# A fused decoder layer: the first group's projection placed ahead of the context's, and group 2 projected from fp32

**Profiler page.** One profiled execution on the slowest core, in us unless ns is written; L12 is line 12 of the kernel. 1 busy time (PEld: TensorE's weight loads), 2 busy tenths in 40 slices (PEclk: granted clock), 3 DMA queues, 4 the chain that ended last, 5 costly groups with the idle time before them and its releaser, 6 DMA issues.

```text
span 122.8 us, 1844 instructions; the slowest of 8 cores (113.1 to 122.8 us)
## 1 busy us (share of the span) xinstructions
PE 115.3 (94%) x543; PEld 86.7 (71%) x543; DVE 90.2 (73%) x164; ACT 91.0 (74%) x285; POOL 59.6 (49%) x66
## 2 busy tenths in 40 slices
PE   6999999999999999999999999999999999999350
PEld 6763566588588688588688769875895888987220
DVE  0099684659969976959989978969759975737451
ACT  4027998697988998889998979779755896667401
POOL 6401978960493089594424072074723354069600
PEclk9999888888888888888888888888888888888755
DMA  2999462546793599931300000000000000000001
GB/s 76 199 292 321 161 234 111 179 101 105 182 304 131 228 366 331 356 132 53 120 0 0 0 0 5 0 0 0 0 3 0 0 0 0 5 3 0 0 0 43
DMA packets 3548, 12.41 MB, mean 101 GB/s; under 512 B 426, under 2 KB 594, under 8 KB 3410
## 3 DMA queue, kind: packets, MB, share of 16 engines
q1 hardware_dynamic: 3538, 12.29, 31.8%
HBM read 12.13 MB, written 0.16 MB: 100 GB/s over the span
## 4 chain that ended last, share of the span: by engine, by line
PE 85%; POOL 3%; POOLq 3%; DVE 3%; ACT 3%; issue 1%; DVEq 0%
PE PA L1385 16%; PE PC L1429 14%; PE PA L1490 14%; PE PD L1470 12%; PE PD L1453 6%; PE PB L1407 4%; PE PD L1350 3%; PE PA L1374 3%; POOL softplus L460 3%; POOLq L71 3%; PE PA L1362 3%; PE PB L1415 2%; PE PD L1465 2%; PE PB L1565 2%; PE PC L1355 2%; PE PD L1507 1%
## 5 line engine op out<-in xcount | busy, mean ns | idle before, releaser
L987 DVE TENSOR_TENSOR_SCAN st<-dA,dBu 128x1024 f32<-128x1024 f32 x8 | 19.2, 2395 | 0.1
L623 ACT ACTIVATE probs<-PC,nbias,rinv 128x256 f32<-128x256 f32 x32 | 17.7, 564 | 2.0 <-DVE nbias L951 1.2
L1429 PE MATMUL PC<-kT,qT 128*128 128x256 f32 x64 | 18.5, 440 | 0.0
L1490 PE MATMUL PA<-wo_sb,attnT 128*128 128x256 f32 x64 | 17.9, 437 | 0.0
L1429 PEld LDWEIGHTS PC<-kT,qT 128*128 128x128 f32 x64 | 13.8, 222 | 4.9 <-issue 2.5
L506 POOL TENSOR_TENSOR y_acc<-y_acc,prod 128x512 f32<-128x512 f32 x6 | 10.6, 1772 | 13.6 <-DVE prod L998 13.6
L496 POOL TENSOR_SCALAR probs<-probs,rsinv 128x256 f32<-128x256 f32 x24 | 12.1, 518 | 9.1 <-DVE rsinv L1101 9.1
L1470 PE MATMUL PD<-pT,qkv 128*128 128x512 f32 x28 | 15.9, 699 | 0.0
L1490 PEld LDWEIGHTS PA<-wo_sb,attnT 128*128 128x128 f32 x64 | 13.9, 223 | 2.8 <-issue 0.6
L562 ACT ACTIVATE square<-qkv 128x128 bf16<-128x128 f32 x48 | 14.2, 298 | 0.4 <-DVE qkv L904 0.2
L638 ACT ACTIVATE dA<-dt,A 128x255 f32<-128x255 f32 x32 | 13.9, 502 | 0.0
(11 more groups left out here) (170 smaller groups left out, 227.3 us busy)
## 6 DMA issues: line engine op xcount, KB each, us to landing
w_sb<-in_w_qkvT SPq DMA_DIRECT2D x7, 512.0 KB, 7.7
b_all<-b_scratch SPq DMA_DIRECT2D x4, 512.0 KB, 9.0
wo_sb<-in_w_oT SPq DMA_DIRECT2D x1, 2048.0 KB, 20.1
c_all<-c_scratch SPq DMA_DIRECT2D x4, 256.0 KB, 10.2
w_sb<-in_c_fc SPq DMA_DIRECT2D x2, 512.0 KB, 18.5
w_sb<-in_c_projT SPq DMA_DIRECT2D x2, 512.0 KB, 5.1
xw<-in_x_w_first SPq DMA_DIRECT2D x2, 384.0 KB, 5.9
par<-in_params_ctx SPq DMA_DIRECT2D x1, 322.5 KB, 3.4
```

The source lines that it names most:

```text
L623: last = nc.scalar.activation(probs[:, s % 2, t, j], PC[:, t, j * L:(j + 1) * L], ACT.Exp, bias=nbias[:, s % 2, k:k + 1], scale=rinv[:, s ...
L987: nc.vector.tensor_tensor_scan(st[:, :, :].rearrange("p n l -> p (n l)"), dA[:, k % 2].rearrange("p n l -> p (n l)"), dBu[:, k % 2].rearra ...
L1429: nc.tensor.matmul(PC[:, t, j * L:(j + 1) * L], qT[:, j * L + t * P:j * L + (t + 1) * P], kT[:, :], start=(j == 0), stop=False, skip_group ...
L1490: last = nc.tensor.matmul(PA[:, t, 0:HID], attnT[:, h, tokens], wo_sb[:, h], start=False, stop=(h == HEADS - 1), skip_group_check=True)
```

**Starting point.**

| core 5, the slowest of the profiled execution | |
|---|---|
| time of the profiled execution | 124.57 us |
| span of core 5 (of all cores) | 122.8 us (113.1 to 122.8) |
| mean granted clock of cores 2 to 5 / of cores 0, 1, 6, 7 | 0.81 to 0.82 / 0.97 to 0.98 |
| TensorE (PE) busy | 115.3 us (94%) |
| VectorE (DVE), ScalarE (ACT), GpSimd (POOL) busy | 90.2, 91.0, 59.6 us |
| chain that ended last, share of TensorE | 85% |

**Computes.**

```python
# attention, B=4, L=256, 16 query heads, 8 key/value heads of 128
q = x @ Wq.T;  k = x @ Wk.T;  v = x @ Wv.T
q, k = rms_norm(q, q_norm_w), rms_norm(k, k_norm_w)
probs = softmax(where(mask, -inf, q @ k.T * scale))
x = layernorm(x + (probs @ v) @ Wo.T)
# state-space branch on the context
c = silu(causal_conv(ctx @ in_proj.T) + conv_b)
dt_low, Bm, Cm = split(x_proj @ c);  dt = softplus(dt_proj @ dt_low + dt_b)
state = state * exp(dt * A) + (dt * c) * Bm      # a scan over the 256 tokens
y = (state . Cm + D * c) * silu(x)
x = layernorm(x + y)
# feed-forward with ternary weights and 8-bit squared relu
x = layernorm(x + quantized_relu2(x @ ternary(c_fc)) @ ternary(c_proj))
```

**Change tried.** The two loads of `xw` are issued ahead of the load of `par`. TensorE projects group 0 before the context, with 20 and 10 multiplications of zeros in place of 30 and 12. `WHOLE` goes from 2 to 3, so that group 2 is projected from fp32 as well and the first split weights are those of group 3. The orders of GpSimd, ScalarE and VectorE are changed to go with it.

```diff
--- before.py
+++ after.py
@@ -35,10 +35,10 @@
 
 RING = 4
 
-WARM_UP = (30, 12)
+WARM_UP = (20, 10)
 FILL = (30, 6, 8, 20)
 
-WHOLE = 2
+WHOLE = 3
 
 SPLIT = range(WHOLE, KV_HEADS)
 
@@ -386,10 +386,10 @@
 
         @block.sync
         def _(sp):
-            sp.dma_start(par[:, :], params_ctx).then_inc(par_in, 16)
-
             for c in range(HC):
                 sp.dma_start(xw[:, c], x_w_first[c]).then_inc(first_in[c], 16)
+
+            sp.dma_start(par[:, :], params_ctx).then_inc(par_in, 16)
 
             def load_weights(g):
 
@@ -507,12 +507,10 @@
                     .then_inc(y_added, 1)
 
             centring()
+            last_identity()
             split_first(0)
+            pool.wait_ge(u_ready, DC)
             split_first(1)
-            last_identity()
-            high_weights(3)
-            pool.wait_ge(u_ready, DC)
-            low_weights(3)
             high_weights(4)
             low_weights(4)
             normalize(0, 0)
@@ -763,20 +761,20 @@
                                      PA[:, 1, :].bitcast(f16)[:, 0:FF // 2], ACT.Copy, bias=-COUNT)\
                     .then_inc(act_qT_ready[0], 1)
 
-            high_xT()
             take_qkv(0)
             squares(0, 0)
             squares(0, 1)
             log_norms(0)
             inverse_norms(0)
+            high_xT()
+            take_qkv(1)
+            squares(1, 0)
+            take_qT(0)
             silu_decay()
             silu_log1p()
-            take_qkv(1)
+            squares(1, 1)
+            silu_sigmoid()
             exp_A()
-            squares(1, 0)
-            take_qT(0)
-            silu_sigmoid()
-            squares(1, 1)
             log_norms(1)
             inverse_norms(1)
             take_qkv(2)
@@ -1201,22 +1199,22 @@
             def apply_x3():
                 apply(2, 0, x3, slice(0, HID))
 
+            take_qkv(0)
             norm_weights()
             add_tap(0, 0)
             add_tap(1, 0)
             add_tap(0, 1)
             add_tap(0, 2)
+            take_k(0)
             add_tap(0, 3)
             add_tap(1, 1)
             add_tap(1, 2)
             add_tap(1, 3)
             silu_magnitude()
-            take_qkv(0)
+            take_kT(0)
+            take_qkv(1)
             low_xT()
-            take_k(0)
-            take_qkv(1)
             silu_exponent()
-            take_kT(0)
             silu(0)
             silu(1)
             row_max(0)
@@ -1568,9 +1566,9 @@
 
             pe.wait_ge(warm_ready, 1)
             keep_warm(WARM_UP[0])
+            project_first()
             project_context()
             keep_warm(WARM_UP[1])
-            project_first()
             project(1, 0)
             project(1, 1)
             pe.wait_ge(const_ready, 3)
```

**Effect.** Run time went down by 5.3%.

The changed kernel takes 118.2 us (median of 4 runs, 117.75 to 118.51); the kernel before took 125.0 us (median of 4, 124.36 to 125.63). The ratio is 0.947, with a 95% interval of 0.939 to 0.954: 5% faster, where 125.8 us was forecast.

The account below looks back on a forecast made before the run. The prediction took TensorE on the slowest cores to bound the kernel. It added +1.1 us for group 2, 0 for the start and +0.1 us for VectorE stalls, +1.2 us in all, to reach 125.8 us, between 124.3 and 127.3 us.

Parts of the forecast that it names:

- TensorE bounds the slowest cores: On the slowest cores TensorE runs without a gap to about 100 us, so time added there reaches the end in full.
- The one alternative in which the fall moved: Group 0 at full speed from 4.7 us (-0.7 us), clock falling some 3 us later (-0.6 us): 124.5 us in all.
- Group 2 from fp32: Projecting group 2 on TensorE takes 4.3 us instead of 3.16 us at a granted clock of 0.81: about +1.1 us.
- The start: Loads, group 0, context and zeros: group 1 starts between 9.9 and 11.5 us instead of 10.63 us; taken as 0.
- The loads: At the kernel's start, 384 KB of xw needs about 4.0 us and is there near 4.7 us.
- The half speed: Group 0 may run partly at half speed, given fewer multiplications of zeros and a gap before xw lands.
- Stalls on VectorE: VectorE gets the context some 4 us later; u and the first row maxima come just about in time: +0.1 us.
- The sum: Whole kernel: +1.1 us for group 2, 0 for the start, +0.1 us for VectorE, together +1.2 us, so 125.8 us.

**Why the prediction was wrong.**

The main cause of the 5% is the granted clock. In the kernel before, in 21 of 22 executions, two to eight of the cores fell from a granted clock of 1.00 to 0.81 (near 12.5 us in the one that was traced) and stayed there as long as TensorE had dense work, and they set the time: in one and the same execution, with the same program, those cores took 121.8 to 122.8 us and the others 113.1 to 113.9 us. The changed kernel keeps all eight cores at 1.00, and its slowest takes 116.3 us.

What spares the clock lies in the new start: with it alone, and group 2 split as before, the kernel took 118.13 us without a fall in four executions. In that start group 0 follows a shorter warm-up with a gap behind it and runs partly at 1.2 GHz: 5.04 to 6.74 us in place of 3.65 to 4.00 us. With nothing but the warm-up of the changed kernel lengthened from 20 to 42 multiplications of zeros, so that group 0 ran at or near full speed, the kernel took 125.73 us, with the fall in every execution. With the order of the kernel before kept and only its start delayed, so that group 0 began at 1.2 GHz and about 2 us later, it took 118.2 to 118.5 us in three of four executions, where the kernel before beside it escaped the fall in one of seven. With only 8 multiplications of zeros in the kernel before, which left a gap but had group 0 soon at full speed (3.74 to 4.94 us), some pair fell in all five executions.

That the short warm-up of the new start spares the clock is thus shown by a single edit. That it does so through the slower group 0 fits all of these runs, but no edit changed the speed of group 0 without the zeros or the gap, so this part is argued.

Point by point:

- **TensorE bounds the slowest cores, so TensorE time added arrives at the end in full.** About right for cores at a clock of 0.81, but the step that failed lies in it: the sum took these cores' fall to 0.81 as given, priced group 2 at that clock, and gave the change's effect on the fall no term. The one alternative in which the fall moved put it 3 us later, for 0.6 us. The table of cores gave the real price before the change was made: the same program 9 us shorter on four of the cores.
- **Group 2 from fp32, +1.1 us at the lower clock.** About right where that clock holds: with group 2 alone changed, the executions with a fall had a median of 125.44 us, against 124.75 us for the kernel before beside them, +0.7 us. At the full clock it cost nothing: the new start with group 2 split took 118.13 us, with group 2 from fp32 118.2 us, and the cores that kept their clock, over all executions, had a median span of 115.65 us with it split and 115.05 us with it from fp32. With the old start it was 113.45 us with group 2 split and 113.15 us with group 2 from fp32. Why it costs nothing there was not looked into.
- **The start, between -0.7 and +0.9 us.** The loads came as estimated: group 0 could begin with them at 3.6 to 4.5 us, estimated 4.7 us. The estimate counted only the first of the two 384 KB loads of xw; the second cost nothing: on core 6 the weight loads of group 0 followed one another at 0.85 us across it. The half speed was named as a risk and came true on every core. Group 1 began 0.2 to 0.7 us later than before on six cores, 1.9 us later on the slowest (12.17 us) and 2.2 us on core 4, so the range held on six cores and was too small for two. In the whole span of a core that kept its clock the new start alone cost 2.2 us (115.65 against 113.45 us), where 0 was in the sum. It was priced by its own duration only, as a loss, when its effect on the clock was the gain.
- **Stalls on VectorE, +0.1 us.** Nothing of size. On core 0 the matmuls of the low-rank step began at the same moment in both kernels, though group 1 had begun 0.65 us later. First the kernel before, then the changed one:

```profile
20.51 1.06 PE L1499 MATMUL PD<-u,par 128*40 128x256 f32 x4
```

```profile
20.51 1.06 PE L1497 MATMUL PD<-u,par 128*40 128x256 f32 x4
```

- **The sum, +1.2 us.** On cores that keep their clock the change costs about that much: their median went from 113.6 to 114.5 us in the two traced executions, and from 113.45 to 115.05 us over all, +1.6 us. That this is near the sum is luck, as the terms are not those of the sum: the start cost 2.2 us in place of 0, and group 2 nothing in place of 1.1 us. The single execution of the kernel before without a fall took 116.15 us, 2 us less than the changed kernel. The gain is that the fall of the slowest cores is gone, about 9 us, less 2.4 us by which the slowest core that keeps its clock became longer (113.9 to 116.3 us): 6.5 us of span.

The other explanations fell. Fewer split products: group 2 alone changed nothing, and the fall comes before group 2. The order and the break between groups 0 and 1: present in the variant with 42 multiplications of zeros, which fell in every execution. The DMA traffic beside the matmuls: with the later loads held as well, a core fell at 10.3 us whose DMA engines were idle from 8 to 11 us, and after the late start a pair fell at 15.8 and 16.0 us with the DMA engines of both its cores idle since 14.5 us. What stays open is what makes the clock fall. Six traced executions had both pairs that fell and pairs that did not. In four of them those that fell were the ones whose group 0 ran faster, but not in that of the kernel before nor in that with group 2 alone changed.

The Trainium skill, page "TensorE: Matmul & The Clock Gate", section "Seeing it yourself", tells of a peak-current limiter that takes a whole die to 13/16 of the clock once three of its cores run dense matmuls, and holds it while the load lasts. The level agrees with the 0.81 of these traces, and so does its holding. The unit does not: here single pairs fell, with cores 4 and 5 alone at 0.82 and the other six at 0.97 or more in two executions of the kernel with group 2 alone changed. For sustained dense matmuls on all cores the same section of the Trainium skill advises to reckon with 1.95 GHz. The trace of the changed kernel does not bear this out: all eight cores kept a granted clock of 1.00 over about 90 us of dense work.

**What to carry to other kernels.**

Look at the spans and clocks of all cores before pricing anything: where cores with the same program stand in two groups at 1.00 and 0.81, the fall of the clock is a term of its own, here 9 us where the start and group 2 cost 2.2 and 0.7 us, and the question is what TensorE did before the first window at less than 1.00. Where a kernel starts heavy fp32 matmuls on all cores at once after a full warm-up, try a shorter one, so that the first of them run at half speed: here this cost about 2 us and spared a fall that costs 9 us. Count such an effect over several executions, since it varies from one to the next (52 of 88 pairs in one kernel, 14 of 16 and 0 of 16 with 42 and 20 multiplications of zeros), and beside the old kernel on the same chip (11 to 23 of 28 pairs on three chips).

**What the hardware showed that was not expected.**

- The granted clock fell from 1.00 to 0.81 within about half a microsecond, on pairs of cores, 4.6 to 8 us after group 0 had begun (at 12.4 us on a core of the kernel before where it began at 6.98 us, at 10.0 us on a core with 42 multiplications of zeros where it began at 4.84 us), and did not come back while TensorE had dense work, some 100 us.
- It can fall when group 0 is over, and even while the core's TensorE does nothing. With 42 multiplications of zeros and the loads held, core 3 had ended group 0 at 9.2 us and then did the short context and multiplications of zeros; the fall came at 10.3 us. With 42 of zeros alone, core 1 fell at 10.0 us, between its zeros (ended at 9.94 us) and group 1 (begun at 10.80 us).
- It fell with no DMA traffic: after a late start, core 4 fell at 15.8 us with its DMA engines idle since 14.5 us.
- The later work, at a clock of 1.00 with DMA engines 78% busy between 20 and 50 us and TensorE busy for 28.3 of 30 us, never made it fall in the changed kernel.
- PEclk shows 1.00 also where matmuls run at 1.2 GHz at the start (0.85 us between weight loads in place of 0.43 us), though it shows 0.5 in the last slices of the page. The half speed at the start is read from durations, not from this column.
